# Attention scores as three products over 64 rows per head, two heads side by side in the array

## The chip, the cores and the metric

The kernel runs on one core of one Trainium2 chip. The metric is the device time of one execution in microseconds (us); lower is better. Engines are called as the profile calls them: PE is TensorE (matmuls), PEld its weight loads, DVE is VectorE, ACT is ScalarE, POOL is GpSimd, SP is SyncE, which here only issues DMAs.

## The reference, cut to what matters

```
xn = layernorm(x)                                  # x: (4, 512, 128)
q, k, v = xn @ Wq, xn @ Wk, xn @ Wv                # 16 heads of 64
probs = softmax(einsum("bind,bjnd->bijn", q, k) / 8)
s = layernorm(xn + (probs @ v) @ Wo) * gamma + beta
g = silu(moe(xn))                                  # 8 experts, 2 chosen per token, width 352
out = x + s * g
```

All is fp32. The scores need nearly full precision, since the weights are large and the softmax is sharp.

## The kernel before, in words

Attention is cut into 32 units, each a batch (512 tokens) times a pair of heads (2 x 64 = 128 channels). `over_units` writes units 0, 1, 30 and 31 out and puts the other 28 in a loop of two units a turn; `slot` is the parity of the unit. Each engine has its own program in an order written by hand, and semaphores tie them together.

For each unit PE does, among other things, the projections of q and k of the next unit (`project`, three fp32r matmuls each, L921 to L923), v (`project_v`, L969), the scores (`scores`, L981 and L982), the transposes of the probabilities (`transposes`, L995), the product of probabilities and v (`attend`, L1007) and the output projection (`out_project`, L1017). A matmul on fp32 operands is two MATMUL instructions in the profile, one on fp32r operands is one.

q and k are kept as a sum of two fp32r parts: ACT copies the high part out of PSUM (`copy_hi`, L493), DVE subtracts it to get the low part (`copy_lo`, L631). These four tiles hold both heads of the pair, head A on partitions 0 to 63 and head B on 64 to 127. `stack_unit` on SP (L285 to L299) then copies them by DMA into stacks of 128 rows for each head: q_hi above q_lo, k_hi twice, k_lo twice, 12 DMAs of 128 KB a unit. So one matmul over 128 rows gives (q_hi + q_lo) k_hi, and a second one (q_hi + q_lo) k_lo: two matmuls for a head and a tile of 128 queries.

The work of a unit has four steps. Before the change a step is one head and two query tiles: (A, tiles 0 and 1), (A, 2 and 3), (B, 0 and 1), (B, 2 and 3). In step n PE writes two PSUM banks of `score`; DVE takes the row maxima (`maxima`, L743 and L745), ACT the exponentials (`exps`, L511), DVE the reciprocals (`inverse`, L751), POOL the scaling (`normalise`, L395); two slots later PE transposes the probabilities into two other banks, from which ACT (L521) and DVE (L764) copy them to `probsT` (the profile's `late`). PE's order in a unit is: scores of step 0, projections of q and k, two groups of four transposes; scores 1, v, transposes; scores 2, output projection, transposes, half of attend; scores 3, transposes, the other half of attend. `scores` of a step waits for the exponentials two steps before it, and in steps 0 and 2 for the stack of its head.

`attend` writes head A to PSUM partitions 0 to 63 and head B to 64 to 127: its matmuls use 64 columns of the array each, and go in pairs. The profile writes this as `128*64` (rows x columns).

SP's order is: load a unit's weights and tokens (`load_unit`, L282 and L283), stack it, and so on in turn; between the stacks of units 0 and 1 it issues four DMAs of 650 KB (L310) that blank the sorted rows for the experts. After attention the experts' phase follows (L1096 on), which the change does not touch.

Of the kernel before, what the change touches and what calls it, by code (L numbers as in the profile page):

```python
# [31 lines left out]
P = 128  # L32
# [13 lines left out]
STEPS = 4  # L46
# [11 lines left out]
def program(nc, x_in, wqkv_in, wo_in, gamma_in, beta_in, router_in, gate_up_in, down_in, out):  # L58
    ctx = ExitStack()
    with ctx:  # L60
# [70 lines left out]
        q_hi = sb("q_hi", [P, SEQ], F32R)  # L131
        q_lo = sb("q_lo", [P, SEQ], F32R)
        k_hi = sb("k_hi", [P, SEQ], F32R)
        k_lo = sb("k_lo", [P, SEQ], F32R)
        q_stack = sb("q_stack", [P, 2, 2, SEQ], F32R)
        k_hi_stack = sb("k_hi_stack", [P, 2, 2, SEQ], F32R)
        k_lo_stack = sb("k_lo_stack", [P, 2, 2, SEQ], F32R)
        v_unit = sb("v_unit", [P, 2, BT, P])
        row_max = sb("row_max", [P, 2, BT])
        exp_bias = sb("exp_bias", [P, 2, BT])  # L140
        exp_sum = sb("exp_sum", [P, 2, BT])
        inv_sum = sb("inv_sum", [P, 2, BT])
# [18 lines left out]
        extra = ctx.enter_context(nc.psum_tensor("extra", [P, SEQ], F32))  # L161
        misc = [bank[0], bank[1]]
# [34 lines left out]
        stack_loaded = [[sem(f"stack_loaded{slot}{kind}") for kind in "AB"] for slot in range(2)]  # L197
# [66 lines left out]
        def _(sp):  # L264
# [20 lines left out]
            def stack_unit(u, slot):  # L285

                for heads in (((A,), (B,)) if is_first(u) else ((A, B),)):
                    for ready, src, stacks in ((q_hi_ready, q_hi, [q_stack[0:DH, slot]]),  # L290
                                               (q_lo_ready, q_lo, [q_stack[DH:P, slot]]),
                                               (k_hi_ready, k_hi, [k_hi_stack[0:DH, slot], k_hi_stack[DH:P, slot]]),
                                               (k_lo_ready, k_lo, [k_lo_stack[0:DH, slot], k_lo_stack[DH:P, slot]])):
                        if A in heads:
                            sp.wait_ge(ready, u + 1)
# [9 lines left out]
            stack_unit(0, 0)  # L305

# [4 lines left out]
            stack_unit(1, 1)  # L311
# [43 lines left out]
        def _(pool):  # L355
# [35 lines left out]
            def normalise(n, kind, half):  # L391
                pool.wait_ge(inv_ready, n + 1)
                pool.sem_inc(pool_turn, 1)
                for it in (2 * half, 2 * half + 1):
                    nc.gpsimd.tensor_scalar(probs[:, kind, it, :], probs[:, kind, it, :],  # L395
                                            inv_sum[:, kind, it:it + 1], 1.0, ALU.mult, ALU.mult)\
                        .then_inc(probs_ready, 1)
# [18 lines left out]
            def unit(u, scatter):  # L416

                n = STEPS * u
                normalise(n, A, 0)
                normalise(n + 1, A, 1)  # L420
                normalise(n + 2, B, 0)
                scatter()
                normalise(n + 3, B, 1)
# [59 lines left out]
        def _(act):  # L483
# [7 lines left out]
            def copy_hi(u, ready, b, hi, hi_ready):  # L491
                act.wait_ge(ready, u + 1)
                nc.scalar.activation(hi[:], misc[b][:], ACT.Copy).then_inc(hi_ready, 1)  # L493
# [3 lines left out]
            for g in range(GROUPS):  # L497
# [3 lines left out]
                if g == 1:  # L501
                    copy_hi(0, q_ready, Q_BANK[0], q_hi, q_hi_ready)
                    copy_hi(0, k_ready, K_BANK[0], k_hi, k_hi_ready)
            split_hi(1)

            def exps(n, kind, half):
# [3 lines left out]
                for it in (2 * half, 2 * half + 1):  # L510
                    nc.scalar.activation(probs[:, kind, it, :], score[:, it, :], ACT.Exp,  # L511
                                         bias=exp_bias[:, kind, it:it + 1], scale=SCALE,
                                         accum_out=exp_sum[:, kind, it:it + 1]).then_inc(exp_ready, 1)

            def copy_probsT(n, u, slot, kind, half):

                if kind == A and half == 0 and from_unit(u, 2):
                    act.wait_ge(attn_ready, u - 1)
                it = 2 * half
                act.wait_ge(probsT_ready, 2 * n + 1)  # L520
                nc.scalar.activation(probsT[:, slot, kind, :, it * P:(it + 1) * P],  # L521
# [11 lines left out]
            def unit(u, slot, turn):  # L533
                nxt, n = 1 - slot, STEPS * u
                if from_unit(u, 2):
                    copy_attn(u - 2, slot)
                if not is_last(u, UNITS):
                    if is_first(u):
                        exps(n, A, 0)
                    for kind in (A, B):  # L540
                        act.wait_ge(stack_loaded[slot][kind], 16 * STACK_DMAS * (turn + 1))
                    copy_hi(u + 1, q_ready, Q_BANK[nxt], q_hi, q_hi_ready)
                if not is_first(u):
                    exps(n, A, 0)
                if from_unit(u, 1):
                    copy_probsT(n - 2, u - 1, nxt, B, 0)
                if not is_last(u, UNITS):
                    copy_hi(u + 1, k_ready, K_BANK[nxt], k_hi, k_hi_ready)
                if from_unit(u, 1):
                    copy_probsT(n - 1, u - 1, nxt, B, 1)  # L550
# [652 lines left out]
```

## Time and profile before

| | us |
|---|---|
| three runs | 643.08 (median), 640.97, 643.39 |
| span of the profiled execution | 640.2 |
| PE busy in it | 582.7 (91%) |
| DVE busy | 460.6 (72%) |
| ACT busy | 355.7 (56%) |
| POOL busy | 287.6 (45%) |
| one unit in the middle of the loop, start to start | 14.53 |

The profiled execution has a span of 640.2 us, and what lies around a span in a timed run comes on top of it; the median of the timed runs is 2.9 us over the span. Attention ends at about 515 us of it. Busy time of PE is the union of the instructions' times; since matmuls overlap, the distance from one start to the next tells what each costs.

### The profile page before, as it was taken

What the parts mean: (1) busy time and instruction counts of PE and PEld (TensorE: products, weight loads), DVE (VectorE), ACT (ScalarE), POOL (GpSimd) and SP (SyncE); (2) the same over time, 40 slices, a digit from 0 to 9 for tenths busy, and PEclk for the clock granted to TensorE, in tenths of its full rate; (3) what the DMA queues carried; (4) which work ended last, traced back from release to release, by engine and by line L of the source; (5) the groups of instructions that cost most, each with busy time, mean ns of one, the idle gap of its engine ahead of it and who ended that gap; (6) DMA issues with size and microseconds to landing.
All of it is one profiled execution on the core that took longest, in us unless ns stands there. A gap on an engine that the chain in (4) does not pass through costs nothing.

```text
span 640.2 us, 13375 instructions
## 1 busy us (share of the span) xinstructions
PE 582.7 (91%) x3352; PEld 421.5 (66%) x3353; DVE 460.6 (72%) x986; ACT 355.7 (56%) x832; POOL 287.6 (45%) x502
## 2 busy tenths in 40 slices
PE   3938899999999999999999999999999989999940
PEld 2826567767777776766777777676677557777730
DVE  6675977777878888787778887778778636666615
ACT  2444566666666666666666666666666533333411
POOL 3121444545445454455544445454554505555532
PEclk9967999999999999999999999999999989999975
DMA  6995356655566666655556666666558512112114
GB/s 230 181 236 136 83 150 152 168 135 139 135 149 154 153 154 154 160 153 135 139 135 152 153 155 154 154 154 156 135 139 201 190 42 54 55 54 54 42 59 162
DMA packets 62096, 88.03 MB, mean 138 GB/s; under 512 B 9488, under 2 KB 26768, under 8 KB 61952
## 3 DMA queue, kind: packets, MB, share of 16 engines
q1 hardware_dynamic: 59808, 83.15, 51.8%
q0 software_dynamic: 2272, 4.69, 2.3%
q8 instruction: 7, 0.11, 0.1%
q14 instruction: 9, 0.07, 0.0%
HBM read 12.30 MB, written 8.40 MB: 32 GB/s over the span
## 4 chain that ended last, share of the span: by engine, by line
PE 79%; DVE 6%; DMA 4%; SPq 4%; issue 3%; ACT 1%; POOL 1%; DVEq 0%; POOLq 0%; ACTq 0%
PE bank L1007 17%; PE score L981 10%; PE score L982 9%; PE bank L995 8%; PE extra L995 8%; PE score L1110 6%; PE bank L1017 4%; PE bank L969 4%; SPq L298 2%; PE bank L921 2%; PE bank L923 2%; PE bank L922 2%; PE extra L1127 2%; PE bank L1117 2%; DMA tokens_t<-tokens_t 1%
## 5 line engine op out<-in xcount | busy, mean ns | idle before, releaser
L395 POOL TENSOR_SCALAR probs<-probs,inv_sum 128x512 f32<-128x512 f32 x256 | 174.0, 691 | 239.3 <-DVE inv_sum L751 237.7
L511 ACT ACTIVATE probs<-score,exp_bias 128x512 f32<-128x512 f32 x256 | 173.4, 683 | 49.9 <-DVE exp_bias L745 49.8
L743 DVE TENSOR_REDUCE row_max<-score 128x2 f32<-128x1024 f32 x128 | 156.6, 1223 | 49.4 <-PE score L982 49.2
L521 ACT ACTIVATE late<-bank 128x512 f32<-128x512 f32 x128 | 76.3, 596 | 87.7 <-PE bank L995 87.6
L1007 PE MATMUL bank<-late,v_unit 128*64 128x512 f32 x512 | 123.8, 605 | 0.0
L981 PE MATMUL score<-k_hi_stack,q_stack 128*128 128x512 f32 x256 | 114.8, 448 | 3.5 <-DMA k_lo_stack<-k_lo 3.3
L982 PE MATMUL score<-k_lo_stack,q_stack 128*128 128x512 f32 x256 | 102.6, 401 | 0.0
L764 DVE COPY late<-extra 128x512 f32<-128x512 f32 x128 | 87.4, 683 | 9.4 <-PE extra L995 9.4
L981 PEld LDWEIGHTS score<-k_hi_stack,q_stack 128*128 128x128 f32 x256 | 49.2, 192 | 59.5 <-ACT probs L511 48.3
L995 PE MATMUL extra<-ident,probs 128*128 128x128 f32 x512 | 77.9, 275 | 5.2 <-DVE late L764 5.2
L995 PE MATMUL bank<-ident,probs 128*128 128x128 f32 x512 | 77.9, 275 | 4.8 <-POOL probs L395 3.6
L995 PEld LDWEIGHTS bank<-ident,probs 128*128 128x128 f32 x512 | 62.4, 142 | 15.6 <-POOL probs L395 4.4
L995 PEld LDWEIGHTS extra<-ident,probs 128*128 128x128 f32 x512 | 60.5, 142 | 6.3 <-issue 5.8
L1007 PEld LDWEIGHTS bank<-late,v_unit 128*64 128x64 f32 x512 | 31.3, 136 | 47.5 <-issue 47.3
L471 POOL DMA_INDIRECT results<-result,rows_index x39 | 39.0, 999 | 50.9 <-DVE rows_t L828 21.9
L982 PEld LDWEIGHTS score<-k_lo_stack,q_stack 128*128 128x128 f32 x256 | 49.5, 193 | 6.0
L511 ACT ACTIVATION_READ_ACCUMULATOR probs<-score,exp_bias 128x1 f32 x256 | 50.9, 199 | 0.0
L751 DVE RECIPROCAL inv_sum<-exp_sum 128x2 f32<-128x2 f32 x128 | 21.1, 165 | 40.8 <-ACT probs L511 39.0
L412 POOL DMA_INDIRECT sorted_rows<-staged,staged_position x32 | 34.4, 1074 | 31.0 <-POOL staged_position L409 27.6
L493 ACT ACTIVATE q_hi<-bank 128x512 fp32r<-128x512 f32 x32 | 19.2, 599 | 44.6 <-PE bank L923 44.6
L578 ACT ACTIVATE probs<-score 128x352 f32<-128x352 f32 x39 | 18.1, 463 | 43.1 <-PE score L1110 43.1
L745 DVE TENSOR_SCALAR exp_bias<-row_max 128x2 f32<-128x2 f32 x128 | 34.5, 270 | 4.4
(131 smaller groups left out, 792.1 us busy)
## 6 DMA issues: line engine op xcount, KB each, us to landing
k_hi_stack<-k_hi SPq DMA_DIRECT2D x128, 128.0 KB, 2.3
k_lo_stack<-k_lo SPq DMA_DIRECT2D x128, 128.0 KB, 2.3
w_unit<-wqk_split SPq DMA_DIRECT2D x32, 256.0 KB, 2.3
tokens_t<-tokens_t SPq DMA_DIRECT2D x32, 256.0 KB, 2.3
q_stack<-q_hi SPq DMA_DIRECT2D x64, 128.0 KB, 2.3
q_stack<-q_lo SPq DMA_DIRECT2D x64, 128.0 KB, 2.4
sorted_rows<-rows SPq DMA_DIRECT2D x4, 650.0 KB, 10.9
rows<-sorted_rows SPq DMA_DIRECT2D x39, 65.0 KB, 1.8
```

Source lines behind the costliest of these rows:

```text
L395: nc.gpsimd.tensor_scalar(probs[:, kind, it, :], probs[:, kind, it, :], inv_sum[:, kind, it:it + 1], 1.0, ALU.mult, ALU.mult)\
L471: nc.gpsimd.indirect_dma_start(out=results, out_offset=bass.IndirectOffsetOnAxis(ap=rows_index[:, s:s + 1], axis=0), in_=result[:, s, :], ...
L511: nc.scalar.activation(probs[:, kind, it, :], score[:, it, :], ACT.Exp, bias=exp_bias[:, kind, it:it + 1], scale=SCALE, accum_out=exp_sum[ ...
L521: nc.scalar.activation(probsT[:, slot, kind, :, it * P:(it + 1) * P], tr_bank[0][:].rearrange("p (j i) -> p j i", i=P), ACT.Copy)\
L743: nc.vector.reduce_max(row_max[:, kind, its], score[:, its, :], AX_X).then_inc(max_ready, 1)
L745: nc.vector.tensor_scalar(exp_bias[:, kind, its], row_max[:, kind, its], -SCALE, None, ALU.mult)\
L764: nc.vector.tensor_copy(probsT[:, slot, kind, :, it * P:(it + 1) * P], tr_bank[1][:].rearrange("p (j i) -> p j i", i=P)).then_inc(copied_b ...
L981: nc.tensor.matmul(score[:, it, :], q, k_hi_stack[:, slot, kind, :], start=True, stop=False)
L982: nc.tensor.matmul(score[:, it, :], q, k_lo_stack[:, slot, kind, :], start=False, stop=True)\
L995: last = nc.tensor.transpose(tr_bank[j][:, jt * P:(jt + 1) * P], probs[:, kind, it, jt * P:(jt + 1) * P], ident[:])
L1007: last = nc.tensor.matmul(misc[PV_BANK[slot]][kind * DH:(kind + 1) * DH, :], v_unit[:, slot, jt, kind * DH:(kind + 1) * DH], probsT[:, slo ...
L1110: nc.tensor.matmul(dst[:, 0:INTER], rows_t[:, s % 2, :], columns(weights, at, INTER), start=True, stop=True).then_inc(ready, 1)
```

## The change

q_hi, q_lo, k_hi and k_lo get two slots each and are read by the matmuls directly; the stacks and their DMAs go. A step is now one query tile and both heads: the two PSUM banks of a step hold head A and head B. For a step PE issues six matmuls over 64 rows: q_hi k_hi for A and for B, q_lo k_hi for A and B, q_hi k_lo for A and B. The weights of head A lie on partitions 0 to 63, those of B on 64 to 127, and so do the rows of k. The product q_lo k_lo is left out. The other edits follow from the new meaning of a step: which tile and head ACT, DVE and POOL work on, with the same counts and sizes of instructions.

```diff
-            def stack_unit(u, slot):
-                for heads in (((A,), (B,)) if is_first(u) else ((A, B),)):
...
-                        for dst in stacks:
-                            for h in heads:
-                                sp.dma_start(dst[:, h, :].bitcast(F32), src[h * DH:(h + 1) * DH, :].bitcast(F32))\
-                                    .then_inc(stack_loaded[slot][h], 16)
...
             load_unit(1, 1)
-            stack_unit(0, 0)
...
-            stack_unit(1, 1)
...
                 load_unit(2 * i + 2, 0)
-                stack_unit(2 * i + 2, 0)
                 load_unit(2 * i + 3, 1)
-                stack_unit(2 * i + 3, 1)
...
-                    for kind in (A, B):
-                        act.wait_ge(stack_loaded[slot][kind], 16 * STACK_DMAS * (turn + 1))
-                    copy_hi(u + 1, q_ready, Q_BANK[nxt], q_hi, q_hi_ready)
+                    copy_hi(u + 1, nxt, q_ready, Q_BANK[nxt], q_hi, q_hi_ready)
...
-            def scores(n, kind, half, slot, turn):
-                if half == 0:
-                    pe.wait_ge(stack_loaded[slot][kind], 16 * STACK_DMAS * (turn + 1))
+            def scores(n, u, it, slot):
+                if it == 0:
+                    pe.wait_ge(k_lo_ready, u + 1)
                 if from_unit(n, 2):
                     pe.wait_ge(exp_ready, 2 * (n - 1))
-                for it in (2 * half, 2 * half + 1):
-                    q = q_stack[:, slot, kind, it * P:(it + 1) * P]
-                    nc.tensor.matmul(score[:, it, :], q, k_hi_stack[:, slot, kind, :], start=True, stop=False)
-                    nc.tensor.matmul(score[:, it, :], q, k_lo_stack[:, slot, kind, :], start=False, stop=True)\
-                        .then_inc(scores_ready, 1)
+                tile = slice(it * P, (it + 1) * P)
+                for q, k in ((q_hi, k_hi), (q_lo, k_hi), (q_hi, k_lo)):
+                    for kind in (A, B):
+                        of_head = slice(kind * DH, (kind + 1) * DH)
+                        last = nc.tensor.matmul(score_pair[it % 2][:, kind, :], q[of_head, slot, tile], k[of_head, slot, :],
+                                                start=q is q_hi and k is k_hi, stop=k is k_lo)
+                last.then_inc(scores_ready, 1)
```

## Rows read from the trace of the kernel before

**Rows 1.** The page: busy time, and the clock in 40 slices.
```profile
PE 582.7 (91%) x3352; PEld 421.5 (66%) x3353; DVE 460.6 (72%) x986; ACT 355.7 (56%) x832; POOL 287.6 (45%) x502
PEclk9967999999999999999999999999999989999975
```

**Rows 2.** Windows: us, busy per engine (instructions), granted clock, DMA share, GB/s.
```profile
32.00:48.00 16.00, 6.21 (x26) 4.31 (x26) 11.85 (x36) 7.11 (x15) 4.25 (x7) 0.64 1.14 236
48.00:64.00 16.00, 13.96 (x66) 10.31 (x66) 8.69 (x16) 7.00 (x17) 2.72 (x4) 0.72 0.54 135
...
112.00:470.00 358.00, 358.00 (x2123) 255.51 (x2121) 280.35 (x493) 235.21 (x567) 173.02 (x298) 1.00 0.60 148
...
303.51:318.05 14.54, 14.54 (x88) 10.35 (x86) 11.38 (x20) 9.53 (x24) 7.01 (x13) 1.00 0.60 149
```

**Rows 3.** Waits of PE from 64 to 480 us: total, times, longest.
```profile
PE extra L995 <- DVE late L764: 1.3, 1, 1.3
PE bank L995 <- POOL probs L395: 0.9, 1, 0.9
```

**Rows 4.** Timeline of PE, step 1 of a unit: start, duration, instruction, count.
```profile
306.39 0.60 PE L995 MATMUL extra<-ident,probs 128*128 128x128 f32 x4
306.74 0.47 PE L981 MATMUL score<-k_hi_stack,q_stack 128*128 128x512 f32 x1
307.06 0.39 PE L982 MATMUL score<-k_lo_stack,q_stack 128*128 128x512 f32 x1
307.28 0.39 PE L981 MATMUL score<-k_hi_stack,q_stack 128*128 128x512 f32 x1
307.51 0.40 PE L982 MATMUL score<-k_lo_stack,q_stack 128*128 128x512 f32 x1
307.75 1.05 PE L969 MATMUL bank<-wqkv,tokens_t 128*128 x8
```

**Rows 5.** Timeline of PE: transposes, attend, then scores.
```profile
301.44 0.27 PE L995 MATMUL extra<-ident,probs 128*128 128x128 f32 x1
...
301.64 0.65 PE L1007 MATMUL bank<-late,v_unit 128*64 128x512 f32 x2
...
302.12 1.03 PE L1007 MATMUL bank<-late,v_unit 128*64 128x512 f32 x4
302.55 1.03 PE L1007 MATMUL bank<-late,v_unit 128*64 128x512 f32 x4
...
302.98 0.60 PE L1007 MATMUL bank<-late,v_unit 128*64 128x512 f32 x2
...
303.51 0.50 PE L981 MATMUL score<-k_hi_stack,q_stack 128*128 128x512 f32 x1
303.85 0.40 PE L982 MATMUL score<-k_lo_stack,q_stack 128*128 128x512 f32 x1
304.09 0.40 PE L981 MATMUL score<-k_hi_stack,q_stack 128*128 128x512 f32 x1
```

**Rows 6.** Timeline of weight loads (PEld), same stretch.
```profile
303.51 0.19 PEld L981 LDWEIGHTS score<-k_hi_stack,q_stack 128*128 128x128 f32 x1 [0.81 <-ACT probs L511]
303.62 0.19 PEld L982 LDWEIGHTS score<-k_lo_stack,q_stack 128*128 128x128 f32 x1
...
303.86 0.19 PEld L981 LDWEIGHTS score<-k_hi_stack,q_stack 128*128 128x128 f32 x1
```

**Rows 7.** Timeline, units 0 and 1; in brackets the idle time before and its releaser.
```profile
42.31 1.09 PE L995 MATMUL extra<-ident,probs 128*128 128x128 f32 x4 [3.91 <-DVE late L764]
...
43.18 0.52 SPq L282 DMA_DIRECT2D w_unit<-wqk_split  x1
...
46.74 0.79 PE L981 MATMUL score<-k_hi_stack,q_stack 128*128 128x512 f32 x1 [3.34 <-DMA k_lo_stack<-k_lo]
...
50.85 0.79 PE L921 MATMUL bank<-xnT_hi,w_unit 128*128 128x512 f32 x1 [2.04 <-DMA tokens_t<-tokens_t]
```

**Rows 8.** Timeline of ACT, step 0's second exponential, and scores of step 2.
```profile
306.98 0.68 ACT L511 ACTIVATE probs<-score,exp_bias 128x512 f32<-128x512 f32 x1
...
309.43 0.48 PE L981 MATMUL score<-k_hi_stack,q_stack 128*128 128x512 f32 x1
```

More of the change, by code:

```diff
@@ L130, in program @@
         w_unit = sb("w_unit", [D, 2, 2, 2, P], F32R)
[L131 to L137, printed above, removed]
+        q_hi = sb("q_hi", [P, 2, SEQ], F32R)
+        q_lo = sb("q_lo", [P, 2, SEQ], F32R)
+        k_hi = sb("k_hi", [P, 2, SEQ], F32R)
+        k_lo = sb("k_lo", [P, 2, SEQ], F32R)
         v_unit = sb("v_unit", [P, 2, BT, P])
[L139 to L142, printed above, removed]
+        row_max = sb("row_max", [P, BT, 2])
+        exp_bias = sb("exp_bias", [P, BT, 2])
+        exp_sum = sb("exp_sum", [P, BT, 2])
+        inv_sum = sb("inv_sum", [P, BT, 2])
         probs = sb("probs", [P, 2, BT, SEQ])
@@ L161, in program @@
         extra = ctx.enter_context(nc.psum_tensor("extra", [P, SEQ], F32))
+        score_pair = [score[:, 0:2, :], score[:, 2:4, :]]
         misc = [bank[0], bank[1]]
@@ L509, in exps, with copy_probsT @@
                     act.wait_ge(probsT_ready, 2 * (n - STEPS + 1))
[L510 to L517, printed above, removed]
+                for kind in (A, B):
+                    nc.scalar.activation(probs[:, kind, it, :], score_pair[it % 2][:, kind, :], ACT.Exp,
+                                         bias=exp_bias[:, it, kind:kind + 1], scale=SCALE,
+                                         accum_out=exp_sum[:, it, kind:kind + 1]).then_inc(exp_ready, 1)
+            def copy_probsT(n, u, slot, it):
+                if it == 0 and from_unit(u, 2):
                     act.wait_ge(attn_ready, u - 1)
-                it = 2 * half
                 act.wait_ge(probsT_ready, 2 * n + 1)
-                nc.scalar.activation(probsT[:, slot, kind, :, it * P:(it + 1) * P],
+                nc.scalar.activation(probsT[:, slot, A, :, it * P:(it + 1) * P],
                                      tr_bank[0][:].rearrange("p (j i) -> p j i", i=P), ACT.Copy)\
@@ L994, in transposes @@
                     for jt in range(BT):
-                        last = nc.tensor.transpose(tr_bank[j][:, jt * P:(jt + 1) * P],
+                        last = nc.tensor.transpose(tr_bank[kind][:, jt * P:(jt + 1) * P],
                                                    probs[:, kind, it, jt * P:(jt + 1) * P], ident[:])
@@ L1039, in unit @@
                 out_weights = early((u - 2) % PAIRS * D) if from_unit(u, 2) else None
-                scores(n, A, 0, slot, turn)
+                scores(n, u, 0, slot)
                 if more:
-                    if is_first(u):
-                        pe.wait_ge(k_lo_ready, 1)
                     project(u + 1, nxt, turn + slot, 0, Q_BANK[nxt], q_ready, next_tokens)
@@ L1053, in unit @@
                 if from_unit(u, 1):
-                    transposes(n - 2, B, 0)
-                scores(n + 1, A, 1, slot, turn)
+                    transposes(n - 2, 2)
+                scores(n + 1, u, 1, slot)
                 if more:
@@ L1062, in unit @@
                 if from_unit(u, 1):
-                    transposes(n - 1, B, 1)
-                scores(n + 2, B, 0, slot, turn)
+                    transposes(n - 1, 3)
+                scores(n + 2, u, 2, slot)
                 if is_last(u, 2):
@@ L1072, in unit @@
                     out_project(u - 2, PROJ_BANK[slot], out_weights)
-                transposes(n, A, 0)
+                transposes(n, 0)
                 if from_unit(u, 1):
@@ L1076, in unit @@
                     attend(u - 1, nxt, (0, 1))
-                scores(n + 3, B, 1, slot, turn)
-                transposes(n + 1, A, 1)
+                scores(n + 3, u, 3, slot)
+                transposes(n + 1, 1)
                 if from_unit(u, 1):
```

133 lines of the change are left out of this document (61 added, 72 removed).

## The prediction

> **What bounds the kernel now.** I read the busy times first, then the windows, then PE's waits, and last the timeline of one unit. PE is busy 91% of the span, and from 112 to 470 us all the time, at the full clock of 2.4 GHz, while DVE is busy 280.35 of 358 us, ACT 235.21 and POOL 173.02 [rows 1, 2]. From 64 to 480 us PE's listed waits are a few single ones near the start, the longest 1.3 us [rows 3]. So the attention loop goes at the pace of PE's instruction stream: a unit takes 14.53 us, and what is taken from or added to PE there moves the end by the same amount, until another engine is full. DVE is nearest, with 11.38 of 14.54 us. Before 64 us it is otherwise: PE is busy 6.21 of 16 us and then 13.96 of 16 us, the mean granted clock is 0.64 and 0.72, so partly at the 1.2 GHz level, and PE waits for DVE, POOL and DMAs in turn [rows 2, 7].
>
> **The change part by part.**
>
> *The matmuls of the scores.* In a steady stream a 512-column fp32r matmul costs 0.234 us from start to start (307.06, 307.28, 307.51, 307.75 in [rows 4]). Four a step and four steps a unit are 16 x 0.234 = 3.74 us a unit now. After it there are 24 instructions over 64 rows. What one costs depends on whether A and B of a pair run at the same time in the two halves of the array. The trace has no instruction over 64 rows. The nearest rows are attend's pairs over 64 columns: they start at 302.12, 302.55 and 302.98, two instructions each (two of the four in the rows "x4"), so 0.43 us a pair [rows 5]. Each of these is half of an fp32 product with 512 columns. The transposes and v, fp32 with 128 columns, go at 0.11 us an instruction (v: eight from 307.75, which last 0.9 us to the next start), that is 0.44 us for 512 columns. So two such instructions in different column halves cost what one costs, and they do run at once. I take the same for row halves: a pair costs one slot of 0.234 us. Bounds: 0.215 us (attend's 0.43 us is two passes; 0.215 each), and 0.468 us if A and B go one after the other. With the value taken: 12 slots x 0.234 = 2.81 us a unit, 0.94 us less than now.
>
> *Entering and leaving the other shape.* Attend shows what a change of the array's shape costs [rows 5]. The last transpose starts at 301.44 and takes 0.11 us of the stream, so attend could start at 301.55 and starts at 301.64: 0.09 us. Its first pair to the second takes 0.48 us instead of 0.43: 0.05 us more. On the way back the last pair starts at 302.98, its stream ends at 303.41, the score matmul starts at 303.51 (0.10 us late) and the next one 0.34 us after it instead of 0.234 (0.106 us more). The second part is a weight load that nothing hides: the loads of the score weights start 0.11 us apart here (303.51, 303.62), while in the stream a load starts with the matmul before it and is hidden by it (303.86) [rows 6]. Where the shape stays the same, from transposes to scores, there is no such loss: 306.39 + 4 x 0.109 + 0.234 = 307.06, the start of the second score matmul [rows 4]. So a change of shape with 128 columns of weights behind it costs 0.20 us. Now there are four a unit, in and out of attend twice. After it every step's scores are an island of 64-row instructions: steps 1 and 2 are entered from transposes and left for v and the output projection (four changes), steps 3 and 0 are entered from attend (which costs a change now too) and left for transposes and projections (two more). That is six more a unit. If a row-half shape costs what the column-half shape costs: 6 x 0.206 = 1.24 us. Bounds: 0 (switching by rows is free; a gain is excluded, since the transitions in question have no loss now), and 0.31 us where the two heads' first loads go one after the other (0.10 + 2 x 0.106), 1.2 + 4 x 0.106 = 1.66 us a unit. I take 1.24, by the only rows that show a change of shape.
>
> The Trainium skill, "TensorEngine Tiling (Array Packing)", section Key Properties, says that changing the tiling mode, not just the tile, drains TensorE, and its list of modes has 64-row tiles as modes of their own; the trace shows the drain only for column tiles (0.09 and 0.10 us). By that rule the six changes are paid; without it the sum below would be lower by the whole of that term.
>
> *Sum in the loop.* 1.24 - 0.94 = 0.30 us more a unit. Units 0 and 1 don't run at PE's pace, so 30 units: +9.0 us.
>
> *DMAs and the stacks.* 384 DMAs of 128 KB go. In the loop they are hidden: PE has no DMA wait there [rows 3], so their going is worth nothing there. At the start it is worth something [rows 7]. Unit 1's scores wait 3.34 us for k_lo_stack, because SP issues 12 stack DMAs only behind the four blanking DMAs; then PE waits 2.04 us for the tokens of unit 2, whose load SP issues at 43.18, behind the stack. After it the scores need only k_lo (long there) and start when the transposes issued at 42.31 are through, near 43.4; the load of unit 2 can be issued once v of unit 0 is done, ten us earlier. Both waits go: 5.4 us. Some of this stretch is at the 1.2 GHz level, which should end sooner with less idling; I take 1 us (0 to 3: about 6 us of work after 50.85 ran in that stretch). What is late next is DVE's routing work in units 0 and 1, which PE already waits for (3.91 us before 42.31) and which stays. Sum: -6.4 us; bounds 0 (DVE takes it all up) and -9.
>
> *The other edits.* Maxima, exponentials, reciprocals, scaling and copies keep their count and size (two banks a step). PE's step waits for exponentials that are done early: those of step 0 end at 307.66, step 2's scores start at 309.43, 1.8 us of cover [rows 8]. No new wait lands on a busy engine: ACT's wait for the stacks goes, PE's for k_lo is met a step and more before. Nothing; if the cover were gone, it would show as ACT or POOL releasing PE.
>
> **The number.** Profiled span 640.2 + 9.0 - 6.4 = 642.8 us; the median of the runs lies 2.9 us over the span, so 645.7 us. Its own range is 640 to 651.
>
> **Rivals.**
> 1. *Switching by rows is free.* For it: the halves of a row split feed the same columns, and no row here says that it costs. Against it: the column split does cost, both ways. Then -0.94 x 30 = -28 us and -6.4: 608.7 us. DVE, at 11.4 us busy of then 13.6, still isn't full.
> 2. *Half of the price*: only the drain, 0.1 us a change, with the loads hidden. 0.6 - 0.94 = -0.34 us a unit, -10 us, and -6.4: 626.5 us.
> 3. *The weight loads of A and B share one path* (slower). Loads are spaced at 0.11 us where nothing else holds them [rows 6], and the record of one is 0.19 us long. If a pair waits for two loads in turn, a slot is 0.30 us instead of 0.234 (0.19 + 0.11), and the first pair of a step pays 0.106 more: 12 x 0.066 + 4 x 0.106 = 1.2 us a unit over my forecast, +36 us: 682 us. It decides from a pair spacing of 0.25 us.
> 4. *The halves don't run at once* (slower; the change doesn't do what it says). 24 x 0.234 instead of 12: 2.81 us a unit more, +84 us over my forecast: 730 us, or 693 if switching were free. Against it: column halves do run at once [rows 5].
>
> The Trainium skill, "TensorE: Matmul & The Clock Gate", Measured speedup vs the span model, gives 3.07 times for four row tiles of 32 rows, which speaks against rival 4; no run here has shown it for fp32r operands.
>
> **Chances.** Forecast 0.45, rival 1 0.22, rival 2 0.13, rival 3 0.08, rival 4 0.12. The time is that of the forecast. The range reaches down to rival 1 and up past the forecast's own range, where a somewhat dearer switch (the 1.66 us above gives 658) lies: 607 to 660 us. Rivals 3 and 4 are left out, 0.20. A measurement of this kernel can tell about 0.5% from no change, so same is 639.9 to 646.3 us. Rivals 1 and 2 and a small part of the forecast (0.07) are faster: 0.42. The forecast lies inside same near its upper edge: 0.20 same, 0.18 slower, with rivals 3 and 4 0.38 slower.
>
> **What would show it.** In the timeline of PE after it: A and B of a pair starting under 0.02 us apart and pairs 0.23 us apart (right), or 0.3 (rival 3), or every instruction 0.23 apart (rival 4). From the last transpose to the first score matmul 0.2 us and from the last pair to the next 128-row matmul 0.3 us (right), or 0.11 and 0.23 (rival 1). A unit of 14.8 us from start to start; 13.6 by rival 1, 14.2 by rival 2. In units 0 and 1 no DMA wait of PE's, and unit 2's projections some 6 us earlier. It would be wrong in another way if PE showed gaps in the loop released by DVE or POOL.

## Result: 637.1 us, 0.7% faster, and the profile after

The changed kernel takes 637.12 us (median of 7 runs, 636.39 to 637.89). The kernel before, run beside it, takes 641.32 us (7 runs, 639.38 to 643.39). The ratio is 0.9927, with a 95% interval of 0.9906 to 0.9948. The forecast was 645.7 us, no clear change and rather up. So the direction was wrong, although the time lies in the range.

The profiled span goes from 640.2 to 636.1 us. The page of the kernel after, busy times and the two lines of the 40 slices that changed:

```profile
span 636.1 us, 13493 instructions
PE 584.5 (92%) x3608; PEld 386.2 (61%) x3609; DVE 458.5 (72%) x986; ACT 358.9 (56%) x832; POOL 288.4 (45%) x502
...
PEclk9969999999999999999999999999999999999975
DMA  6930111111111111111111111111150522121124
```

PE has 256 instructions more (eight more score instructions in each of 32 units) and is busy 1.8 us longer, in a span 4.1 us shorter. So the gain isn't work taken off PE; it is idling or slow time that went. The clock's third slice (32 to 48 us) reads 6, as before, and the fourth 9, where it read 7 in [rows 1].

The windows of the kernel after, in the columns of [rows 2] (us, busy time and instructions of PE, PEld, DVE, ACT and POOL, granted clock, DMA share, GB/s):

```profile
32.00:48.00 16.00, 9.43 (x47) 6.38 (x44) 14.06 (x39) 8.56 (x19) 4.23 (x7) 0.68 0.34 83
48.00:64.00 16.00, 14.85 (x96) 9.20 (x94) 13.45 (x37) 8.72 (x21) 4.41 (x7) 1.00 0.09 34
112.00:470.00 358.00, 358.00 (x2296) 227.98 (x2296) 275.74 (x489) 233.86 (x560) 170.66 (x292) 1.00 0.12 42
299.37:314.08 14.71, 14.71 (x96) 9.34 (x94) 11.30 (x20) 9.63 (x23) 7.01 (x13) 1.00 0.11 40
```

In the loop PE is still busy in every microsecond at the full clock. A unit, here from its first projection matmul to that of the next (299.37 to 314.08; [rows 2] goes from scores to scores), takes 14.71 us instead of 14.54. The DMA share falls from 0.60 to 0.12, and nothing in the loop gets faster by it. From 48 to 64 us the granted clock is 1.00, where it was 0.72.

I followed the gain along one marker, the first projection matmul of each unit. For unit 2 it starts at 44.88 us (50.85 before), for unit 3 at 60.31 (68.04), for unit 4 at 78.67 (86.75), for unit 31 at 475.93 (478.85). So:

| stretch | change |
|---|---|
| start, up to unit 4 | -8.1 us |
| 27 units, 14.522 us before and 14.713 after | +5.2 us |
| after unit 31's projections | -1.2 us |
| sum, 640.2 to 636.1 | -4.1 us |

Each of these comes from one profiled execution. A second profile of the changed kernel (the fourth run below) has unit 4 at 77.50 us, 1.2 us earlier than 78.67, and the same period of 14.713 us; so the start is known to about a microsecond, the loop far better.

The start after, from the timeline (start, duration; in brackets the idle time before and its releaser):

```profile
42.28 1.09 PE L967 MATMUL extra<-ident,probs 128*128 128x128 f32 x4 [3.91 <-DVE late L735]
43.30 0.80 PE L954 MATMUL score<-k_hi,q_hi 64*128 64x512 f32 x2
...
44.88 0.79 PE L892 MATMUL bank<-xnT_hi,w_unit 128*128 128x512 f32 x1
```

```profile
31.90 0.50 SPq L279 DMA_DIRECT2D w_unit<-wqk_split  x1
32.61 0.52 SPq L280 DMA_DIRECT2D tokens_t<-tokens_t  x1
```

Against [rows 7]: the wait of 3.91 us for DVE stays to the hundredth, the two waits for DMAs behind it (3.34 and 2.04 us) are gone, and SP issues unit 2's loads at 31.90, not at 43.18. The stretch at the lower clock level (granted 0.50, 1.2 GHz) shrinks too, as one window of each kernel shows, first before, then after:

```profile
36.50:57.00 20.50, 10.43 (x31) 7.68 (x32) 10.50 (x28) 6.40 (x16) 4.59 (x7) 0.50 0.76 179
```

```profile
36.80:47.00 10.20, 5.84 (x19) 4.01 (x20) 8.82 (x25) 3.82 (x10) 3.75 (x6) 0.50 0.03 13
```

Before, PE was busy half of those 20.5 us; the level rose only at 57 us. After it rises at 47 us. Near the end a second, small piece of the same kind: the 17 us around the first matmuls of the experts, again before and after:

```profile
513.00:530.00 17.00, 14.58 (x72) 10.57 (x69) 6.43 (x22) 6.16 (x11) 2.54 (x5) 0.90 0.18 47
```

```profile
509.00:526.00 17.00, 14.94 (x81) 10.16 (x78) 7.07 (x25) 6.63 (x12) 2.54 (x5) 1.00 0.23 52
```

Before, 3.4 us of it (517.8 to 521.2) ran at 1.2 GHz; after, none. This lapse doesn't belong to one of the two kernels. With the new scores the seventh run below has it (514.5 to 517.9) and takes 161.5 us from unit 31's projections to the end, against 160.1 in the changed kernel; with the old scores the second and third runs don't have it and take 159.4 and 159.5 us, against 161.4 before. Of all profiles, four of six with the old scores have it and two of nine with the new ones. What brings it on isn't shown, so this 1.2 us can't be put down to the change.

Now the loop. Step 1 after, the place of [rows 4] (a row "x2" is the instruction of head A and that of head B):

```profile
301.30 0.60 PE L967 MATMUL extra<-ident,probs 128*128 128x128 f32 x4
301.83 0.50 PE L954 MATMUL score<-k_hi,q_hi 64*128 64x512 f32 x2
302.17 0.40 PE L954 MATMUL score<-k_hi,q_lo 64*128 64x512 f32 x2
302.40 0.39 PE L954 MATMUL score<-k_lo,q_hi 64*128 64x512 f32 x2
302.72 1.16 PE L940 MATMUL bank<-wqkv,tokens_t 128*128 x8
```

Two things are to be read here. The second and third pair start 0.23 us apart, and in the records A and B of a pair start 3 to 4 ns apart: a pair is one slot. And both edges cost: 301.30 + 4 x 0.109 = 301.74, the first pair starts 0.09 us after that, and the second pair 0.34 us after the first instead of 0.23. Leaving, 302.40 + 0.23 = 302.63 and v starts at 302.72. Steps 3 and 0, entered from attend (310.30 is the end of step 3; the transposes that leave it are the last row):

```profile
309.41 0.50 PE L954 MATMUL score<-k_hi,q_hi 64*128 64x512 f32 x2
309.74 0.39 PE L954 MATMUL score<-k_hi,q_lo 64*128 64x512 f32 x2
309.98 0.40 PE L954 MATMUL score<-k_lo,q_hi 64*128 64x512 f32 x2
310.30 0.66 PE L967 MATMUL bank<-ident,probs 128*128 128x128 f32 x4
```

Worked out from the starts of single instructions, each as what the two starts at an edge take beyond the steady stream on either side: transposes to scores 0.193 us, scores to v or the output projection 0.184, scores to transposes 0.147, scores to projections 0.192. Attend to scores is 0.196 to 0.202, about as before (0.199 to 0.207). These are of one unit, and leaving is counted from head B's start, 3 ns behind A's. The mean over the 23 units between 120 and 460 us, counted from the first start of each pair throughout, is 0.197, 0.187, 0.150 and 0.197 us. The weight loads of a step say where the second part comes from:

```profile
301.83 0.18 PEld L954 LDWEIGHTS score<-k_hi,q_hi 64*128 64x128 f32 x2 [0.17 <-ACT probs L487]
301.94 0.19 PEld L954 LDWEIGHTS score<-k_hi,q_lo 64*128 64x128 f32 x2
302.17 0.19 PEld L954 LDWEIGHTS score<-k_lo,q_hi 64*128 64x128 f32 x2
```

The releaser in the first row has no part in it: step 1 waits for the exponentials of the unit before, which ended some 3 us earlier, and step 2 (304.69) pays the same 0.09 us with none that ends near it. The first pair's loads, A's and B's together, start only when the transposes have drained, and the next pair's come 0.11 us later, as in [rows 6]; from then on a pair's loads start with the pair before them and are hidden. (In the expectations below, "unit 5" at 86.7 and 78.7 us is the marker called unit 4 here.)

### The profile page after: what moved, and what is told of

It is laid out like the page before. It is cut to its first block, busy times and chain, and to the rows that moved or that the text cites. A ratio compares the mean times of both kernels' runs of the same rounds, so it can differ in the third digit from the quotient of the medians.

```text
span 636.1 us, 13493 instructions
## 1 busy us (share of the span) xinstructions
PE 584.5 (92%) x3608; PEld 386.2 (61%) x3609; DVE 458.5 (72%) x986; ACT 358.9 (56%) x832; POOL 288.4 (45%) x502
## 4 chain that ended last, share of the span: by engine, by line
PE 81%; DVE 9%; DMA 3%; issue 2%; ACT 1%; POOL 1%; DVEq 0%; SPq 0%; POOLq 0%; ACTq 0%
PE bank L979 17%; PE score L954 17%; PE bank L967 9%; PE extra L967 8%; PE score L1078 6%; PE bank L940 5%; PE bank L989 5%; PE bank L892 3%; PE bank L893 2%; PE bank L894 2%; PE extra L1095 2%; DVE row_max L716 2%; PE bank L1085 2%; PE bank L1095 1%; ACT probs L487 1%
## 5 line engine op out<-in xcount | busy, mean ns | idle before, releaser
L967 PE MATMUL bank<-ident,probs 128*128 128x128 f32 x512 | 79.3, 278 | 4.4 <-POOL probs L371 3.5
L967 PEld LDWEIGHTS bank<-ident,probs 128*128 128x128 f32 x512 | 59.3, 142 | 22.5 <-issue 13.7
L954 PE MATMUL score<-k_hi,q_hi 64*128 64x512 f32 x256 | 64.7, 502 | 0.1
L954 PEld LDWEIGHTS score<-k_hi,q_hi 64*128 64x128 f32 x256 | 24.1, 185 | 61.2 <-ACT probs L487 52.8
L954 PE MATMUL score<-k_hi,q_lo 64*128 64x512 f32 x256 | 51.3, 397 | 0.0
L954 PE MATMUL score<-k_lo,q_hi 64*128 64x512 f32 x256 | 51.0, 395 | 0.0
L940 PEld LDWEIGHTS bank<-wqkv,tokens_t 128*128 128x128 f32 x256 | 31.0, 191 | 13.1 <-issue 12.0
```

The lines of the kernel that those rows point to most:

```text
L940: last = nc.tensor.matmul(misc[b][:, jt * P:(jt + 1) * P], x_unit[:, slot, jt * P:(jt + 1) * P], w, start=True, stop=True)
L954: last = nc.tensor.matmul(score_pair[it % 2][:, kind, :], q[of_head, slot, tile], k[of_head, slot, :], start=q is q_hi and k is k_hi, stop ...
L967: last = nc.tensor.transpose(tr_bank[kind][:, jt * P:(jt + 1) * P], probs[:, kind, it, jt * P:(jt + 1) * P], ident[:])
```

## The experiments

Thirteen kernels ran. The theory: the change gains at the start, by the order of SP's queue, and pays in the loop, by six more changes of the array's shape. Rivals: the stack DMAs' traffic cost something in the loop; the loop's loss has another source than the edges; the gain at the start needs the new scores.

### The start: the order of SP's queue

**One.** The kernel before, with unit 1's stack and unit 2's load put ahead of the four blanking DMAs:

```
             stack_unit(0, 0)
+            load_unit(2, 0)
+            stack_unit(1, 1)
             sp.wait_ge(blank_ready, 1)
             ...  (the four blanking DMAs)
-            stack_unit(1, 1)
             sp.dma_start(wo[:], wo_in).then_inc(wo_loaded, 16)
+            stack_unit(2, 0); load_unit(3, 1); stack_unit(3, 1)
```

> The kernel before, with only SP's order changed at the start: the load of unit 2 and the stack of unit 1 are issued ahead of the four blanking DMAs instead of behind them. The scores keep their 128 rows and the stacks. Theory: of the change's gain, the 8.1 us by the projections of unit 5 come from the start alone, where PE waited 3.3 us for the stack of unit 1 and 2.0 us for the tokens of unit 2 and then ran longer at the 1.2 GHz level, and have nothing to do with the shape of the matmuls. Then this kernel takes about 8 us off the kernel before (641.3 to 633), its loop stays at 14.53 us a unit, and it is about 4 us faster than the changed kernel. Rival: the gain came from the DMAs being gone (384 of 128 KB, the DMA share falls from 0.60 to 0.12) and not from their order; then this one gains under 3 us.

Measured: 640.46 us, ratio 0.9972 (0.9954 to 0.9989). Unit 2's projections start at 44.66 us, as early as in the changed kernel, so this part needs none of the new scores. But unit 4's start at 86.41, only 0.3 us earlier than before, and the runs keep 1.9 us (642.38 to 640.46) of the 8 expected. What was won is lost at one wait, in PE's timeline, and its reason is in SP's:

```profile
68.43 0.79 PE L985 MATMUL score<-k_hi_stack,q_stack 128*128 128x512 f32 x1 [9.68 <-DMA k_lo_stack<-k_lo]
```

```profile
40.47 7.19 SPq L314 DMA_DIRECT2D sorted_rows<-rows  x4
47.71 6.36 SPq L315 DMA_DIRECT2D wo<-wo_in  x1
54.11 1.11 SPq L298 DMA_DIRECT2D q_stack<-q_hi  x2
```

The blanking DMAs (650 KB each) occupy SP for 7.19 us of issuing, the issue of wo behind them takes 6.36 us, and unit 2's stack is issued only at 54.11. The loop is at 14.525 us a unit. The gain had moved into a new wait.

**Two.** The blanking DMAs in two halves, wo late:

```
+            blank((0, 1)); load_unit(2, 0); stack_unit(1, 1); stack_unit(2, 0)
+            blank((2, 3)); load_unit(3, 1); wo; stack_unit(3, 1)
```

> The kernel before, with SP's order at the start changed again: two blanking DMAs after the stack of unit 0, then the load of unit 2, the stacks of units 1 and 2, the other two blanking DMAs, the load and the stack of unit 3. So no stack is queued behind more than two blanking DMAs. Theory: the start's gain is one of order; the earlier order only moved the wait from unit 1 to unit 2, whose stack was behind all four blanking DMAs (PE waited 9.7 us for it). Now both waits go, unit 5's projections start at about 79 us (86.7 before, 78.7 in the changed kernel), and the time is 7 to 8 us under the kernel before (about 633.5), and under the changed kernel. Rival: with the stacks in the way there is always a stack or a load that is late; then unit 5's projections come at 84 us or later, and the gain is under 3 us.

Measured: 638.98 us, ratio 1.0002 (0.9988 to 1.0016), no change. Unit 2's projections start at 44.97 us, unit 4's at 84.50. No stack is waited for, but now wo is: PE asks for it at the end of unit 1, and the next score matmul stands behind that wait:

```profile
67.23 0.79 PE L989 MATMUL score<-k_hi_stack,q_stack 128*128 128x512 f32 x1 [7.97 <-DMA wo<-wo_in]
```

**Three.** The same with wo behind unit 1's stack, and the second half of the blanking DMAs after load 3:

```
+            blank((0, 1)); load_unit(2, 0); stack_unit(1, 1); wo; stack_unit(2, 0)
+            load_unit(3, 1); blank((2, 3)); stack_unit(3, 1)
```

> The kernel before, with SP's order at the start changed a third time: two blanking DMAs after unit 0's stack, the load of unit 2, the stack of unit 1, the weights of the output projection (wo), the stack of unit 2, the load of unit 3, the other two blanking DMAs, the stack of unit 3. In the kernel with the spread blanking DMAs PE stood 8.0 us before unit 2's scores, because wo, which it waits for at the end of unit 1, had been issued last. Theory: the start's gain is one of order alone. Now the waits for the stack of unit 1, the tokens of unit 2 and wo all go; the projections of unit 4 start at about 79 us (86.7 before, 78.7 in the changed kernel; these are the times that the earlier texts give to unit 5), the loop stays at 14.53 us, and the time is 1.2% under the kernel before, 0.5% under the changed kernel. Rival: a queue in which the 12 stack DMAs of a unit take 8 us leaves no room for the blanking ones, and another wait of several us turns up; then the gain is under 0.6%.

Measured: 636.38 us against 641.6 on the same chip, ratio 0.9922 (0.9902 to 0.9943). The stacks and the 128-row scores are all there, the unit is 14.518 us, and the kernel is as fast as the changed one, though by 0.8% and not by the 1.2% expected. Unit 2's projections start at 45.27, unit 3's at 60.80, unit 4's at 81.42. The two largest of PE's waits from 40 to 480 us (total, times, longest; the others are two of 0.7 and 0.3 us, for DVE and ACT):

```profile
PE extra L1003 <- DVE late L772: 5.3, 2, 4.0
PE bank L1003 <- POOL probs L403: 2.8, 1, 2.8
```

No DMA is among them. The wait for POOL is 0.6 us in the changed kernel; the 2.2 us more are most of the 2.8 us by which unit 4 comes later here. The profiled execution (634.66 us) is one of the three faster ones of six, and the lapse of the clock near the end is missing in it: of its 7.3 us less than the span before, 5.3 are at the start and 1.9 behind unit 31's projections.

**Four.** The changed kernel again, beside the third:

> The changed kernel again, on the same chip as the reordered kernel, so that the two can be compared. Theory: 0.7% under the kernel before and 0.5% over the reordered kernel. Rival: the two are equal, since the reordered one loses at the start what its shorter unit (14.53 against 14.71 us) gains.

Measured: 637.56 us, ratio 0.994 (0.9925 to 0.9954), unit 14.713. The two intervals overlap: reordering alone and the whole change give the same within what was measured, and neither is clearly better.

**Five.** The changed kernel with the 24 stack DMAs of the first two units and all the later ones put back where they were; no instruction reads the stacks, ACT waits for them as before, PE doesn't (the two k stacks share one slot):

```
             load_unit(1, 1)
+            stack_unit(0, 0)
             ...  (blanking)
+            stack_unit(1, 1)
             ...
+                stack_unit(2 * i + 2, 0)
```

> The changed kernel, with the stack DMAs and SP's order put back as in the kernel before, but nothing reads the stacks (the two stacks of k have one slot, for room), and PE does not wait for them; ACT waits for them before it overwrites q_hi, as before. Theory: the 384 DMAs cost nothing in the loop (14.71 us a unit, as without them), and the start loses what it gained, because the load of unit 2 is again issued at 43 us: unit 2's projections start at about 51 us instead of 44.9, and the time is about 644, 7 us over the changed kernel. Rival A: the traffic itself slows PE, ACT or DVE in the loop; then a unit takes more than 14.75. Rival B: the wait for the stack was what counted at the start, not the load; then the time stays near 637.

Measured: 642.52 us, ratio 1.0047 (1.0031 to 1.0063), so slower than before, where the changed kernel was faster. Unit 2's projections wait, and the loop doesn't:

```profile
49.25 0.80 PE L918 MATMUL bank<-xnT_hi,w_unit 128*128 128x512 f32 x1 [4.55 <-DMA tokens_t<-tokens_t]
```

```profile
112.00:460.00 348.00, 348.00 (x2229) 221.81 (x2226) 267.04 (x474) 227.88 (x547) 165.13 (x282) 1.00 0.59 146
```

The unit is 14.713 us, exactly that of the changed kernel, at a DMA share of 0.59 instead of 0.12: the traffic costs the loop nothing, and the first rival falls. Unit 4's projections start at 84.23, 5.6 us later than with the stacks gone: most of the start's gain is those DMAs standing in SP's queue.

### The loop: the edges of the islands

**Six.** The changed kernel, with the first half of v put between the second and third pair of step 1, which adds two changes of shape and no work:

```
                 for q, k in ((q_hi, k_hi), (q_lo, k_hi), (q_hi, k_lo)):
+                    if between and k is k_lo:
+                        between()          # v tiles 0 and 1; tiles 2 and 3 follow the scores
```

> The changed kernel, with the first two of v's four tiles moved in between the second and the third pair of score matmuls of step 1. No instruction is added; the island of 64-row instructions is cut in two, so there are two more changes of shape a unit. Theory: a change of shape costs by itself (0.184 us out to v, 0.193 us in, as measured in the changed kernel), so a unit takes 0.38 us more (14.71 to 15.09), and the time is 12 us over the changed kernel (about 649). Rival: what is seen at the edges of an island is the start of a step (waits, first loads) and not the shape; then nothing changes (14.71, within 1 us).

Measured: 651.23 us, ratio 1.015 (1.013 to 1.017), unit 15.113 us, 0.40 us more. PE's timeline:

```profile
308.56 0.50 PE L957 MATMUL score<-k_hi,q_hi 64*128 64x512 f32 x2
308.89 0.40 PE L957 MATMUL score<-k_hi,q_lo 64*128 64x512 f32 x2
309.22 0.71 PE L940 MATMUL bank<-wqkv,tokens_t 128*128 x4
309.86 0.50 PE L957 MATMUL score<-k_lo,q_hi 64*128 64x512 f32 x2
310.30 0.71 PE L940 MATMUL bank<-wqkv,tokens_t 128*128 x4
```

So two changes cost 0.20 us each, by the time of the whole unit. That is the price measured by itself, and it is no wait in disguise: nothing in the program waits for a semaphore between the first half of v and the third pair, nor between that pair and the second half, and the two edges of this island of one pair still take 0.39 us together (0.09 before the pair, 0.43 instead of 0.23 to v's next start, and 0.21 instead of 0.11 to the one behind it).

**Seven.** One head after the other, to see whether the halves run together only because neighbours in the program are in different halves:

```
-                for q, k in (...):
-                    for kind in (A, B):
+                for kind in (A, B):
+                    for q, k in (...):
```

> The changed kernel, with the six score matmuls of a step in the order A, A, A, B, B, B instead of A, B, A, B, A, B. Theory: the halves run at once only where an instruction for the one half stands next to one for the other, and two of the same half go one after the other at 0.233 us. Of six instructions only the third and the fourth can overlap, so a step takes 5 slots instead of 3: 8 x 0.233 = 1.9 us more a unit, 16.6 us a unit, and 50 to 60 us over the changed kernel (about 693). Rival: the order does not matter, since the weights of the other half are loaded ahead and its matmuls overtake; then 14.7 us a unit and no change.

Measured: 638.43 us (3 runs), ratio 0.994 (0.9919 to 0.996), unit 14.740 us. The timeline has the same three pairs, which in the records start 10 ns apart instead of 3 to 4:

```profile
302.22 0.51 PE L954 MATMUL score<-k_hi,q_hi 64*128 64x512 f32 x2
302.55 0.41 PE L954 MATMUL score<-k_hi,q_lo 64*128 64x512 f32 x2
302.79 0.40 PE L954 MATMUL score<-k_lo,q_hi 64*128 64x512 f32 x2
```

My theory that the two heads must alternate fell: with A, A, A, B, B, B the first of B still starts with the first of A. The Trainium skill, "TensorE: Matmul & The Clock Gate", The mechanism (in the part on packing small matmuls), has matmuls in program order both in start and in end; these rows don't agree with it within a step. The rows name no head; that the first two are A's and B's is read from their operands, and the wider 10 ns is the only sign that the program's new order reached the chip.

**Eight.** The changed kernel with only two of the three products (q_hi k_lo is left out):

```
-                for q, k in ((q_hi, k_hi), (q_lo, k_hi), (q_hi, k_lo)):
+                for q, k in ((q_hi, k_hi), (q_lo, k_hi)):
```

> The changed kernel without the third product, q_hi k_lo: 8 pairs of score matmuls a unit instead of 12; the scores lose that part of their precision. Theory: PE sets the pace of the loop, so a unit loses 4 x 0.233 = 0.93 us (14.71 to 13.78) and the time 27 us (about 610). Rival: DVE (11.2 us busy a unit) or the chain from scores to scaled probabilities is nearly the bound; then a part of the 0.93 us comes back as waits of PE for ACT, DVE or POOL, and the time falls by under 20 us.

Measured: 615.24 us, ratio 0.9576 (0.9553 to 0.9599), unit 13.897 us, 0.82 less. Four slots of 0.233 are 0.93; the rest comes back at one edge:

```profile
304.64 0.40 PE L954 MATMUL score<-k_hi,q_lo 64*128 64x512 f32 x2
305.08 0.48 PE L989 MATMUL bank<-wo,attnT 128*128 x2
```

0.44 us from the last pair to the output projection, where the changed kernel has 0.32: DVE's k_lo, which the projection waits for, ends at 304.95, and the projection's first weight load starts at 305.08. That is the rival's wait, though only 0.11 us of it. So a pair is worth a slot, and even a shorter loop is still PE's: PE is busy 347.15 of 348 us.

**Nine and ten.** Attend in one piece behind the transposes of step 0, in the changed kernel and in the one before; a change of shape less, and two less:

```
-                    attend(u - 1, nxt, (0, 1))
+                    attend(u - 1, nxt, range(BT))
                 ...  (scores of step 3, transposes of step 1)
-                if from_unit(u, 1):
-                    attend(u - 1, nxt, (2, 3))
```

> The changed kernel, with the two halves of attend put together, both behind the first transposes of step 2, so that step 3's transposes are followed by the scores of the next unit at once. The changes of shape go from ten a unit to nine: transposes-attend-scores-transposes-attend-scores (five changes) becomes transposes-attend-scores-transposes-scores (four). Theory: one change less is 0.20 us less a unit (14.71 to 14.51), 6 us in all (about 631). Rival: the scores of step 3 come 1.9 us later and DVE, ACT and POOL cannot even that out, since DVE has 3.5 us to spare in a unit; then PE waits for probabilities in the next unit's transposes and the time stays or rises.

> The kernel before, with the same move of attend's second half. Here only attend has another shape (four changes a unit), and the move takes away two: one way in (0.093 + 0.049 us) and one way out (0.093 + 0.106 us). Theory: 0.34 us less a unit (14.53 to 14.19), 10 us in all (about 631). Rival: as for the changed kernel, PE waits for probabilities instead.

Measured: 671.0 us, ratio 1.0459 (1.0437 to 1.0481), and 678.33 us, ratio 1.0569 (1.0546 to 1.0592). Both units are 15.7 us, more than a microsecond longer. PE's waits from 112 to 460 us, of the changed and then of the kernel before with this edit:

```profile
PE bank L892 <- ACT attnT L502: 20.1, 23, 0.9
```

```profile
PE bank L921 <- ACT attnT L527: 25.3, 22, 1.2
```

Once a unit the projection of k waits for ACT's copy of the attention, which now comes late because it follows the whole of attend. The price of the edges can't be read from these two.

**Eleven.** The first and the tenth together:

> The kernel before with both edits: SP's new order at the start, and attend's halves together. Theory: the two gains are in different stretches and add up: 8 + 10 = 18 us, about 623 us, faster than both kernels. Rival: attend in one piece makes PE wait, so only what the start gives (about 633) is left, or less.

Measured: 676.13 us, ratio 1.053 (1.0503 to 1.0558); the unit is the tenth's 15.708 us with the same wait. The 2.2 us between the two are the first edit's gain at the start.

**Twelve.** The changed kernel with the scores of step 1 directly behind those of step 0: eight changes of shape a unit instead of ten.

```
                 scores(n, u, 0, slot)
+                scores(n + 1, u, 1, slot)
                 ...  (projections, output projection, transposes)
-                scores(n + 1, u, 1, slot)
```

> The changed kernel, with the scores of step 1 moved up behind those of step 0, so that the two make one island of 64-row instructions. Nothing is added or left out; the changes of shape go from ten a unit to eight. Theory: 0.38 us less a unit (14.71 to 14.33), the reverse of the split island (which cost 0.40), 11 us in all: about 626. Rival: the order does more work than hiding shapes: v waits for q_lo, which came 0.9 us before it was needed, and step 1's scores stood in between; and step 1's scores need step 3's exponentials of the unit before, which end just then. Then PE waits for ACT and DVE and the time is that of the changed kernel or over it.

Measured: 643.12 us, ratio 1.0062 (1.0043 to 1.0081), unit 14.833 us, 0.12 more instead of less. Inside the joined island the seam is free:

```profile
301.96 0.39 PE L954 MATMUL score<-k_lo,q_hi 64*128 64x512 f32 x2
302.19 0.40 PE L954 MATMUL score<-k_hi,q_hi 64*128 64x512 f32 x2
```

0.23 us from the third pair to the fourth. The two changes are saved (0.38 us), and 0.50 us comes back elsewhere: the start from transposes to v and from v to transposes rises from 0.11 to 0.20 and to 0.23, and the output projection starts 0.50 us after the last pair before it instead of 0.32, with some 0.1 us of an uncovered load. All three are waits: DVE's q_lo ends at 305.29 and v's first load starts at 305.42; ACT's copy `late` ends at 306.39 and the transposes' load starts at 306.51; DVE's k_lo ends at 308.48 and the output projection's load starts at 308.60. So the seam bears out the price, and the rival holds for the rest: the scores of step 1, where they stood, had been covering these waits.

**Thirteen.** The twelfth, and the scores of step 2 behind the transposes of step 0:

> The joined kernel, with the scores of step 2 moved behind the first transposes, right ahead of attend: one change of shape less again (seven a unit). Theory: another 0.19 us less a unit (14.14), 6 us, about 620. Rival: step 2's scores come 1.8 us later, and DVE had less than 1 us between them and its maxima; the probabilities of step 2 come late and PE waits, as when attend was put in one piece; then it is slower than the joined kernel.

Measured: 672.34 us, ratio 1.0516 (1.0494 to 1.0538), unit 15.733 us. Its wait:

```profile
PE bank L989 <- DVE k_lo L604: 22.1, 22, 1.0
```

The output projection, with nothing of step 2 ahead of it, waits for DVE's k_lo once a unit. As in the ninth, the order has less than a microsecond to give.

## Why the prediction was wrong

The mechanisms were the right ones and the two large terms have the forecast sign; they nearly cancel, so that errors of a few microseconds in each turned the sign of the sum. The step that failed is the price in *Entering and leaving the other shape*: 1.24 us for six changes, read from one, where the runs show about 1.1. With the measured 0.19 us a unit in place of 0.30, the forecast's own sum for the span is +5.7 - 6.4 = -0.7 us instead of +2.6; the start, sized 1.7 us too small, took it further the same way. 645.7 - 637.1 = 8.6 us, by terms:

- *Slots.* A pair is one slot: forecast 0.234 us, measured 0.232 to 0.233. Twelve instead of sixteen save 0.93 us a unit. Right, and the eighth run shows it by leaving one out. Rival 4 (halves not at once) is out by the 3 to 4 ns.
- *Changes of shape.* Forecast 6 x 0.206 = 1.24 us a unit. Measured 2 x 0.193 + 2 x 0.184 + 0.147 + 0.192 = 1.09 us in one unit, and 2 x 0.197 + 2 x 0.187 + 0.150 + 0.197 = 1.12 by the means. This is the step that was mis-sized: the price was read from a single change, attend to scores, and laid on all six; leaving for the transposes costs less. Net of the slots it is +0.16 us by the edges of one unit, +0.18 by the means, and +0.19 by the unit's period. Rivals 1 and 2 (free, and half) are out, by the sixth run above all. The Trainium skill's rule ("TensorEngine Tiling (Array Packing)", Key Properties), that a change of tiling mode drains TensorE, holds for 64-row tiles too: 0.09 us of drain at 301.74 to 301.83, with the uncovered load on top.
- *Loop.* The forecast was 30 units x 0.30 = +9.0 us; it was 27 x 0.19 = +5.2. **3.8 us of the miss**, some 0.6 of it only because three of the 30 units stand under start and tail in my table. At this size a price wrong by 0.02 us, six times a unit, is 3 us of the kernel.
- *Weight loads of A and B.* They run together (0.18 us for both). Rival 3 is out.
- *Start.* Forecast -6.4 us, measured -8.1. The two waits went as said: unit 2's projections are 6.0 us earlier ("some 6 us"). The next unit gave 1.8 us more, for which I have only one reason in the rows, that PE left the 1.2 GHz level at 47.0 us and not at 57.0; I had put 1 us on that, inside 0 to 3. **1.7 us.** DVE is next late, as forecast, with the same 3.91 us.
- *Tail.* -1.2 us; it wasn't in the sum, and as the lapse behind it comes and goes in kernels of both kinds, nothing ties it to the change. **1.2 us.**
- *Span to median.* I added 2.9 us from three runs of before; over seven runs it is 1.1 us there (641.32 against 640.2) and 1.0 us after. **1.9 us.** Each of the seven runs after is 1.7 to 1.8 us over its own span; the rest of such a difference is how far the profiled execution lies from the median. Had the forecast been of the ratio, this part wouldn't have entered.
- *DMAs in the loop, copies, waits.* Worth nothing, as forecast; the fifth run puts all the traffic back and the unit stays at 14.713 us. No gap of PE's in the loop is released by DVE or POOL.

So is shown: what the change itself gains, it gains at the start (runs one, three and five), and its new scores by themselves make a unit longer (sixth, with the period of 14.71 against 14.52). The chances were wrong too: with +9.0 and -6.4 at such uncertainty the forecast's sum of +2.6 us could easily come out below nothing, and I had put only 0.07 of its 0.45 on faster. That the time lies inside 607 to 660 us says little, as the range was wide enough to reach down to rival 1.

Left open: what brings the 3.4 us at 1.2 GHz near the end into some executions. A kernel with the new order of SP's queue and a cheaper score loop wasn't found; the third run is 0.2% from the changed kernel, inside the intervals.

## What to carry to other kernels

Running two 64-row products in the halves of the array is one slot for both, but every island of such instructions between 128-row work costs its two edges, here 0.15 to 0.20 us each: it pays only where it saves more slots than its edges are worth (here four slots a unit, 0.93 us, against six edges, about 1.1), or, which no run here achieved, where the islands can be joined without using up the cover of what stands behind them (run twelve: the seam was free, the whole was slower). DMAs that the loop hides may still be costly at the start, where they stand in one queue before the loads that matter: read the queue's own timeline there, since moving a few issues (run three) gave what the whole rewrite gave. Where two terms of opposite sign nearly cancel, spread the chances over both signs.

## What the runs showed of the hardware that I had not expected

- The halves run together even if the program has A, A, A and then B, B, B (starts 10 ns apart, pairs 0.24 us apart).
- A step's first loads for both heads start at once and take 0.18 us together.
- A change of shape isn't one price: 0.15 us from 64-row scores to fp32 transposes, 0.18 to 0.20 for the others.
- The issue of one DMA took 6.36 us of SP's time behind four blanking DMAs of 650 KB.
- A wait of PE's for a semaphore of about 0.1 us shows as no idle time of PE: the waits list of the twelfth run is empty from 112 to 460 us, and three such waits are there (found by setting the end of DVE's or ACT's instruction beside PE's next weight load, 0.12 to 0.13 us later).
- A DMA share of 0.59 against 0.12 changed neither PE's stream nor the unit's period (14.713 us both).
